# Mamba scan: first rows loaded ahead of later batches' stores, turned drives in three PSUM banks and three steps ahead, rings of four

### What is the reference?

```
delta = softplus(dt @ dt_proj.T + dt_b)              # (B, T, 128)
dA  = exp(delta[..., None] * A)                      # A: (128, 16)
dBx = delta[..., None] * Bmat[:, :, None, :] * xc[..., None]
h = h * dA_t + dBx_t                                 # over the 512 rows
y = einsum('bdn,bn->bd', h, C_t)                     # sum over 16 states
y = (y + xc * D_param) * silu(z)
```

### Which lines change?

- SP stores batch 0's rows, then streams the first steps (the smaller of 8 and the fifth B step, 6 with the new kinds), then stores the rows of batches 1 to 3, then streams the rest.
- Batch 0 has kinds of its own: 6 D, 2 G and 8 A instead of 4, 2 and 10. The other batches keep theirs.
- Batch 3's rows are copied by VectorE ahead of a_neg, and TensorE makes them ahead of the last time_step.
- Turned drives have three PSUM banks (4, 5, 7) and are turned three steps ahead; `scaled` and the decays of A steps are rings of four, and scale_drive runs four steps ahead.
- DX is turned in the batch's own sum bank, at n = 8, and kept at n = 13; skip(b) comes after it; copy_dx comes at n = 14, for batch 0 between decay(0) and decay(1).
- GpSimd's drives of G steps come three steps ahead; B columns of batch 3 are kept at step 6 instead of 8.

```diff
-KINDS = "DGAAADAADAGADAAA"
-STEPS_OF = lambda kinds: [k for k in range(NB * NS) if KINDS[k % NS] in kinds]
+KINDS = "DGDADADADAGADAAA" + 3 * "DGAAADAADAGADAAA"
+STEPS_OF = lambda kinds: [k for k in range(NB * NS) if KINDS[k] in kinds]
...
-    DECAY, A_BANK, DX_BANK, BT_BANK = (2, 3), (4, 5), 6, (2, 2, 2, 1)
+    DECAY, A_BANK, DX_BANK, BT_BANK = (2, 3), (4, 5, 7), 6, (2, 2, 2, 1)
...
-            return decay_sb[:, i % 3, :], A_STEPS[i - 3] if i >= 3 else None
+            return decay_sb[:, i % 4, :], A_STEPS[i - 4] if i >= 4 else None
...
-            for b in range(NB):
+            keep_rows(0)
+            first = min(AHEAD, B_STEPS[4])
+            for k in range(first):
+                stream(k)
+            for b in range(1, NB):
                 keep_rows(b)
-            for k in range(NB * NS):
+            for k in range(first, NB * NS):
                 stream(k)
...
-                if k + 2 in G_STEPS:
-                    drive(k + 2)
+                if k + 3 in G_STEPS:
+                    drive(k + 3)
...
             decay(0)
+            copy_dx(0)
             decay(1)
             keep_dxT(0)
             scale_drive(A_STEPS[0], range(TT))
-            keep_sel(NB - 1)
             for k in range(NB * NS):
                 b, n = k // NS, k % NS
                 if k >= 2:
                     decay(k)
-                if k == 2:
-                    copy_dx(0)
-                if n == NS - 5 and b < NB - 1:
+                if n == NS - 3 and b < NB - 1:
                     keep_dxT(b + 1)
-                if n == NS - 3 and b < NB - 1:
+                if n == NS - 2 and b < NB - 1:
                     copy_dx(b + 1)
-                ahead = k + 3
+                ahead = k + 4
...
             keep_bt(2)
+            v.wait_ge(sel_ready, NB)
+            v.wait_ge(sel_copied, NB - 1)
+            v.wait_ge(bt_turned, NB - 2)
+            v.wait_ge(rows_kept, 16 * (NB - 2))
+            v.tensor_copy(sel[(NB - 1) % 2], bank[0:ROWS, 6, :]).then_inc(sel_copied, 1)
             v.wait_ge(a_exp, 1)
...
             turn_b(2)
+            select(3)
             time_step(3)
-            select(3)
...
             def skip(b):
 
+                pe.wait_ge(dxt_ready, b + 1)
+                pe.matmul(bank[:, b % 2, :], dskip[:], XC[:, b, :], start=True, stop=False, skip_group_check=True)
+
+            def turn_dx(b):
+                pe.wait_ge(dx_ready, b + 1)
                 if b == 1:
                     pe.wait_ge(bt_ready, NB)
                 if b >= 2:
                     pe.wait_ge(yz_ready, b - 1)
-                pe.matmul(bank[:, b % 2, :], dskip[:], XC[:, b, :], start=True, stop=False, skip_group_check=True)
-
-            def turn_dx(b):
-                pe.wait_ge(dx_ready, b + 1)
-                pe.wait_ge(dxt_ready, b)
                 for t in range(TT):
-                    tr = pe.transpose(core.tiles(7)[:, t, :], DX[:, b, t * P:t * P + P], core.ident[:])
+                    tr = pe.transpose(core.tiles(b % 2)[:, t, :], DX[:, b, t * P:t * P + P], core.ident[:])
...
-                if a >= 2:
-                    pe.wait_ge(h_ready, LEAD + A_STEPS[a - 2] + 1)
+                if a >= 3:
+                    pe.wait_ge(h_ready, LEAD + A_STEPS[a - 3] + 1)
...
-                if k + 1 in A_STEPS:
-                    turn_drive(k + 1)
+                if k + 3 in A_STEPS:
+                    turn_drive(k + 3)
...
-                if k % NS == NS - 6 and k // NS < NB - 1:
+                if k % NS == NS // 2 and k // NS < NB - 1:
                     turn_dx(k // NS + 1)
```

More of the change, by code:

```diff
@@ L36 @@
 LEAD = 4
-KINDS = "DGAAADAADAGADAAA"
-STEPS_OF = lambda kinds: [k for k in range(NB * NS) if KINDS[k % NS] in kinds]
+KINDS = "DGDADADADAGADAAA" + 3 * "DGAAADAADAGADAAA"
+STEPS_OF = lambda kinds: [k for k in range(NB * NS) if KINDS[k] in kinds]
 A_STEPS, D_STEPS, G_STEPS, B_STEPS = (STEPS_OF(x) for x in ("A", "D", "G", "DG"))
-C_FILLS, B_FILLS = NB * NS // AHEAD, len(B_STEPS) // NB
+C_FILLS, B_FILLS = NB * NS // AHEAD, [len(B_STEPS[b::NB]) for b in range(NB)]
 LATE_EXPERTS = 8
@@ L249, in combine @@
     tiles = range(b * TT, b * TT + TT)
-    v.wait_ge(core.back_in[b], 16 * B_FILLS + 16 * TOPK * layer)
+    v.wait_ge(core.back_in[b], 16 * B_FILLS[b] + 16 * TOPK * layer)
     for k in range(TOPK):
@@ L716, in mamba @@
     c_sb, dbx = late_w1[:, 0:8, :], late_w1[:, 8:12, :]
-    b_sb, scaled, dxT, decay_sb = (late_w2[:, x:y, :] for x, y in ((0, 4), (4, 7), (7, 9), (9, 12)))
+    b_sb, scaled, dxT, decay_sb = (late_w2[:, x:y, :] for x, y in ((0, 4), (4, 8), (8, 10), (10, 14)))
     pads = core.w2all[:].rearrange("p e k n -> p (e k n)")[:, (LATE_EXPERTS + 4) * T:]
@@ L720, in mamba @@
     h = tabs[:, 0:4 * T].rearrange("p (i n) -> p i n", n=T)
-    kind = lambda k: KINDS[k % NS]
+    kind = lambda k: KINDS[k]
     before = lambda steps, k: sum(j < k for j in steps)
-    DECAY, A_BANK, DX_BANK, BT_BANK = (2, 3), (4, 5), 6, (2, 2, 2, 1)
+    DECAY, A_BANK, DX_BANK, BT_BANK = (2, 3), (4, 5, 7), 6, (2, 2, 2, 1)
     def decay_of(k):
@@ L985, in keep_dxT @@
                 act.wait_ge(dxt_turned, b + 1)
-                act.activation(dxT[:, b % 2, :], bank[:, 7, :], ACT.Identity).then_inc(dxt_ready, 1)
+                act.activation(dxT[:, b % 2, :], bank[:, b % 2, :], ACT.Identity).then_inc(dxt_ready, 1)
             def scale_drive(k, tiles):
@@ L992, in scale_drive @@
                     act.wait_ge(bt_ready, b + 1)
-                    act.wait_ge(adrive_ready, LEAD + a - 2)
+                    act.wait_ge(adrive_ready, LEAD + a - 3)
                 for t in tiles:
-                    ins = act.activation(scaled[:, a % 3, t * P:t * P + P], dxT[:, b % 2, t * P:t * P + P], ACT.Identity,
+                    ins = act.activation(scaled[:, a % 4, t * P:t * P + P], dxT[:, b % 2, t * P:t * P + P], ACT.Identity,
                                          scale=b_turned[:, b, t, n:n + 1])
@@ L1176, in scan @@
                     v.wait_ge(adrive_ready, LEAD + a + 1)
-                    driven = bank[:, A_BANK[a % 2], :]
+                    driven = bank[:, A_BANK[a % 3], :]
                 else:
@@ L1201, in _ @@
                     delta(b + 1, n // 2)
-                if k == 8:
+                if k == 6:
                     keep_bt(NB - 1)
@@ L1348, in turn_drive @@
                 pe.wait_ge(scaled_ready, LEAD + a + 1)
-                if a >= 2:
-                    pe.wait_ge(h_ready, LEAD + A_STEPS[a - 2] + 1)
+                if a >= 3:
+                    pe.wait_ge(h_ready, LEAD + A_STEPS[a - 3] + 1)
                 for t in range(TT):
-                    tr = pe.transpose(core.tiles(A_BANK[a % 2])[:, t, :], scaled[:, a % 3, t * P:t * P + P], core.ident[:])
+                    tr = pe.transpose(core.tiles(A_BANK[a % 3])[:, t, :], scaled[:, a % 4, t * P:t * P + P], core.ident[:])
                 tr.then_inc(adrive_ready, 1)
```

### Where does the old version spend its time?

The page is one execution under the profiler, slowest core; times in us unless marked ns, Lnnn a source line. Parts: engine busy times, 40 slices in busy tenths (PEclk is TensorE's granted clock), DMA queues, the critical chain, the costliest instruction groups (busy, mean ns, idle before and its releaser), DMA issues.

```text
span 790.1 us, 18436 instructions
## 1 busy us (share of the span) xinstructions
PE 631.8 (80%) x4645; PEld 443.3 (56%) x4645; DVE 501.3 (63%) x1485; ACT 414.6 (52%) x973; POOL 405.4 (51%) x482
## 2 busy tenths in 40 slices
PE   5975787788865699999287799999878746999990
PEld 2322333345552599999153355555446525999990
DVE  5646888786663266554378889898636632665544
ACT  2585779782420255656075567676653203656550
POOL 5205887885677154545267534344434671545550
PEclk9996999999996699999588599999999866999995
DMA  7307566656815322221618321211002163222215
GB/s 221 114 7 247 184 207 199 178 156 226 288 41 117 62 79 72 72 71 43 185 31 280 126 60 44 65 42 42 3 1 94 38 120 61 81 69 73 71 43 166
DMA packets 81706, 84.57 MB, mean 107 GB/s; under 512 B 14216, under 2 KB 59400, under 8 KB 81368
## 3 DMA queue, kind: packets, MB, share of 16 engines
q1 hardware_dynamic: 72536, 70.42, 30.3%
q0 software_dynamic: 5632, 11.58, 4.7%
q10 hardware_dynamic: 3456, 1.59, 1.2%
HBM read 61.01 MB, written 22.54 MB: 106 GB/s over the span
## 4 chain that ended last, share of the span: by engine, by line
PE 33%; DVE 5%; issue 3%; DMA 3%; POOL 2%; ACT 2%; SPq 2%; DVEq 0%; POOLq 0%; ACTq 0%
PE bank L661 7%; PE bank L670 6%; PE bank L2197 5%; PE bank L2128 3%; PE bank L2131 2%; DVE t_peak L1948 2%; PE bank L2173 2%; PE bank L2307 2%; POOL xrows L418 2%; PE bank L2298 2%; PE bank L654 1%; DVE X L255 1%; DMA xrows<-t_front,t_e_slot 1%; DMA work<-results 1%; SPq L1607 1%
## 5 line engine op out<-in xcount | busy, mean ns | idle before, releaser
L1948 DVE TENSOR_REDUCE t_peak<-bank 128x1 f32<-128x512 f32 (+2 forms) x192 | 103.9, 591 | 10.1 <-PE bank L2131 8.3
L1358 PE MATMUL bank<-UN,ident 128*128 128x512 f32 x128 | 71.2, 643 | 33.4 <-POOL UN L860 27.0
L860 POOL TENSOR_TENSOR UN<-m_tabs,w1all 128x512 f32<-128x512 f32 x64 | 84.6, 1336 | 21.0 <-DVE m_tabs L1187 18.1
L462 ACT ACTIVATE m_dx_tiles<-bank,m_e_b1all 128x128 f32<-128x128 f32 x224 | 63.8, 368 | 53.4 <-PE bank L661 53.4
L462 ACT ACTIVATE t_v_tiles<-bank,t_e_b1all 128x128 f32<-128x128 f32 x224 | 63.9, 368 | 52.0 <-PE bank L661 41.5
L426 POOL DMA_INDIRECT results<-m_XC,m_e_to_row x56 | 53.8, 962 | 66.4 <-DVE m_XC L577 61.4
L426 POOL DMA_INDIRECT results<-t_A,t_e_to_row x56 | 53.9, 962 | 65.8 <-DVE t_A L577 62.7
L567 DVE COPY UN<-w1all 128x512 f32 x112 | 48.0, 428 | 42.1 <-PE bank L661 34.7
L661 PE MATMUL bank<-m_XC,UN 128*128 128x128 f32 x448 | 60.9, 280 | 0.0
L670 PE MATMUL bank<-w2all,m_dx_tiles 128*128 x448 | 60.2, 278 | 0.6 <-DVE m_XC L577 0.6
L661 PE MATMUL bank<-t_A,UN 128*128 128x128 f32 x448 | 60.7, 280 | 0.0
(11 more groups left out here) (325 smaller groups left out, 1408.2 us busy)
## 6 DMA issues: line engine op xcount, KB each, us to landing
w1all<-bc_rows SPq DMA_DIRECT2D x64, 256.0 KB, 3.6
w1all<-in_e_w SPq DMA_DIRECT2D x6, 1024.0 KB, 11.4
w2all<-bc_rows SPq DMA_DIRECT2D x24, 256.0 KB, 3.9
work<-results SPq DMA_DIRECT2D x16, 256.0 KB, 5.1
m_dx_tiles<-xrows SPq DMA_DIRECT2D x56, 64.5 KB, 1.8
t_v_tiles<-xrows SPq DMA_DIRECT2D x56, 64.5 KB, 1.8
t_tabs<-stacks SPq DMA_DIRECT2D x32, 96.0 KB, 2.1
work<-stacks SPq DMA_DIRECT2D x32, 96.0 KB, 2.2
```

Source lines behind the costliest of these rows:

```text
L462: ins = act.activation(e.hid[:, mp, f * P:f * P + P], core.tiles(2 + mp)[:, f, :], ACT.Gelu, bias=row(e.b1all, x)[:, f:f + 1])
L860: g.tensor_tensor(hc[:, k % 4, :], h[:, k % 4, :], c_sb[:, k % AHEAD, :], ALU.mult).then_inc(hc_ready, 1)
L1358: pe.matmul(bank[:, b % 2, :], core.ident[:], hc[:, k % 4, :], start=False, stop=last, skip_group_check=True)\
L1948: v.tensor_reduce(peak[p][:, a, ss[0]:ss[-1] + 1, qt], bank[:, f, 0:len(ss) * w].rearrange("p (j n) -> p j n", n=w), AX_X, ALU.max).then_i ...
```

### What were the times without the change?

| | us |
|---|---|
| median of 3 runs | 790.9 |
| profiled execution | 791.88 |
| its span | 790.1 |
| start of scan 0 | 63.89 |
| start of scan 16, 32, 48 | 94.79, 124.45, 154.09 |
| start of gate(3) | 182.62 |

### Faster or slower?

The kernel now needs 3.6% less time.

The changed kernel takes 763.39 us in the median of four runs (761.67 to 763.93) against 791.03 us (790.47 to 794.76), a ratio of 0.9637 with a 95% interval of 0.9604 to 0.9671: 27.6 us less. The forecast was 763.5 us.

What follows compares the result with a forecast made beforehand. ScalarE was taken as the bound, stalled 4.99 us at keep_dxT behind TensorE's turn_dx. Gains of 28.2 us less 0.7 took the span from 790.1 to 762.6, median 763.5 us; forecast range 759 to 767 (chance 0.55), overall 758 to 777.

Steps and rivals of the forecast that it cites:

- Head: Before scan 0: first loads ahead of the later stores start scan 0 at 55.05 instead of 63.89, gain 8.8 us.
- The copy on VectorE at no cost, the store in time: Ahead of the stage: batch 3's copy fills a VectorE gap near 46.7, batch 1's store lands by about 42; cost 0.
- rival (c): Batch 1's store lands late behind ten loads, VectorE stands at the copy; 5 us late gives 768.5; (a) or (c) 0.25.
- Batch 0: Scan 0 to scan 16: VectorE's work from scan 2 sets the pace, scan 16 moves from 94.79 to 80.5.
- Batches 1 and 2: Stall gone, ScalarE bound by its own work: 24.4 us instead of 29.65 each, gain 10.5 us.
- The stall itself: ScalarE's 4.99 us idle ahead of keep_dxT, waiting for turn_dx; shifts of 6.6 us against 5.0 remove it.
- The waits for turned drives: VectorE's gaps behind turned drives, 10.8 us, follow from ScalarE's stall and from turning only one step ahead.
- Rings of four: In batches 1 and 2 the four `scaled` slots have their turns 2.5 to 3 us early, so ScalarE needn't wait.
- Batch 3 and the end: From scan 48 at 129.3: GpSimd becomes the bound, gate(3) at 154.4 instead of 182.62, 28.2 us in all.
- the allowance: Over the whole gain: three engines at 98% of their time will not fit without a gap, 0.7 us off.
- Rival (d): TensorE stays at 1.2 GHz through the stage: about 822 us; chance 0.04 with any other loss beyond the whole gain.
- The rule against it: VectorE's two-SBUF-input delta operations and GpSimd exclude each other: about 3 us less gain, 766.5, chance 0.1.

Runs made afterwards that it cites:

- u_order: The changed kernel with SP storing the rows of all four batches before the first load, VectorE's early copy staying: 763.82 us.
- u_copy: The changed kernel with ScalarE copying batch 3's rows after decay(0), the early loads staying: 765.38 us.
- n_norm: The changed kernel with ScalarE's eight first_norm activations moved from batches 1 and 2 to batch 3: 767.37 us.
- u_turn: The changed kernel with turn_dx back at n = 10, keep_dxT at 11 and copy_dx at 13: 773.14 us.
- u_lead: The changed kernel with TensorE turning a drive one step ahead instead of three: 776.45 us.
- u_rings: The changed kernel with `scaled` and the decays of A steps in rings of three instead of four: 766.45 us.
- n_vec: The changed kernel with first_norm moved to batch 3 and one D step (state 8) made an A step in batches 1 and 2: 768.55 us.

### Why was the prediction right, point by point?

- **Head (8.8 us).** Measured 10.68 - 1.89 = 8.79. The size was right, the cause was given to the wrong half: the prediction put it under the first loads going ahead of the later stores. u_order shows these worth 0.15 us as long as VectorE's early copy is there, u_copy the copy 0.65 as long as the early loads are; they are two remedies for one wait.
- **The copy on VectorE at no cost, the store in time.** Both as worked out: the copy took 0.68 us in a gap, and rival (c) had no part; loads went out from 31.00 to 36.7, the second store at 36.75.
- **Batch 0 (scan 16 at 25.45 us after scan 0).** 25.99, with 1.18 us of VectorE idle ahead of scan 2 where 1.3 were worked out. The rest is the delta operation at n = 7: by the distance of starts it takes 1.34 us, and 0.58 was counted. TensorE's half clock did no harm, and was shorter than assumed: granted 0.51 from 54 to 57 us, after TensorE had done 0.63 us of work from 49.97 to 53, and 1.00 again from 58.
- **Batches 1 and 2 (24.4 us each, bound by ScalarE).** 24.57, but the step "ScalarE is then bound by its work" failed: n_norm took 1.5 us from it without effect. The bound was VectorE, mis-sized at 23.9 us: its four delta operations were counted with 2.94 us together and take 3.71 by the distance of starts, the last alone 1.49 for 0.58. That ScalarE's 24.4 us, the wrong bound, lie within 0.2 us of VectorE's real 24.57 is luck. The stall itself went as said, and u_turn brings back 11.1 us.
- **The waits for turned drives** were called a follow-up of the stall and of the one-step lead together. u_lead separates them: the lead alone is worth 8.8 us, nearly as much as the stall.
- **Rings of four** were credited with keeping ScalarE free; u_rings shows 0.02 us. At this pace three are enough.
- **Batch 3 and the end (28.2 us added up, 27.5 after the allowance).** The stage is 27.67 us shorter. GpSimd is the last, as said: VectorE waits 4.34 us ahead of gate(3), and the prediction's numbers make it 154.4 - 129.3 - 20.5 = 4.6. From scan 48 to gate(3) it is 24.72 us for 25.1.
- **The sum.** By the prediction's terms the stage is 154.4 - 53.21 = 101.2 us, 101.9 with its allowance of 0.7, which had no row behind it; 101.74 was measured. The errors of the parts are +0.05, +0.54, twice +0.17 and -0.4 us. That the median is met to 0.1 us is luck: the kernel before alone moved by 5 us between sets of runs.
- **Rival (d)** was said to decide from two thirds of the full clock on; 22.4 of 29.7 us is three quarters. The clock of 1.00 in batches 1 to 3 rules it out either way.
- **The rule against it** was priced at 3 us less gain. GpSimd's share of the time rose to 98% and the delta operations did slow down, by 1.3 us per batch, of which about 0.7 is new: some 2 us in three batches. It was in the right direction and had more in it than the rows of before showed: in n_vec one operation lost 3.5 us. By the Trainium skill (SBUF — State Buffer, Who interferes with whom) the later of the two waits for the whole of the other's instruction. The DX operation at 90.81 agrees: it ends some 0.6 us after the drive that began before it; in n_vec, where it begins first, it is the drive that grows, to 1.73 us. The 4.20 us go beyond it: that wait spans several GpSimd instructions in a row, not one.

The parts undone one by one sum to 8.0 + 11.1 + 8.8 + 1.4 = 29.3 us, 1.6 more than the change's 27.7. How the parts overlap in that remainder was not tried. Nor were the third PSUM bank, GpSimd's drives three steps ahead and the earlier B columns of batch 3 undone by themselves.

### What carries over to other kernels?

When the largest idle time of a full engine is one stall per period, move the producer earlier and the consumer later in their queues and count both shifts against the stall; here 6.6 us against 5.0 predicted its end. Before crediting a gain to one edit, ask whether another edit of the same change removes the same wait. And where VectorE and GpSimd are both nearly full, count VectorE's operations with two SBUF inputs at the length that they have beside GpSimd (here up to 1.55 us, once 4.20), not at their 0.67 us alone; taking away a GpSimd operation that starts just before such a one can pay even when GpSimd is not the bound.

### What did the runs show that I had not expected?

How fast TensorE is ahead of the stage differs between executions, and with it where the stage starts. Windows from 26 to 30 us, first of the kernel before, then of the changed one, whose code up to there is the same:

```profile
26.00:30.00 4.00, 4.00 (x7) 1.02 (x6) 2.78 (x4) 1.27 (x2) 0.00 (x0) 0.57 0.37 77
```

```profile
26.00:30.00 4.00, 4.00 (x16) 2.08 (x16) 1.49 (x3) 3.27 (x7) 0.00 (x0) 1.00 0.36 70
```

At 0.57 (part of the stretch at 1.2 GHz) TensorE starts 7 matmuls in it, at 1.00 (2.4 GHz) 16. But only half of the 3.24 us comes from this stretch. TensorE earlier in the kernel before, then in the changed one:

```profile
14.52 3.58 PE L1275 MATMUL bank<-w2all,m_tabs 128*128 128x512 f32 x6
25.34 1.10 PE L1288 MATMUL bank<-m_XC,m_wstep 128*128 128x512 f32 x2 [1.94 <-issue]
```

```profile
13.79 2.74 PE L1282 MATMUL bank<-w2all,m_tabs 128*128 128x512 f32 x6
23.76 1.10 PE L1295 MATMUL bank<-m_XC,m_wstep 128*128 128x512 f32 x2 [1.93 <-issue]
```

The same matmuls start 1.58 us apart already, 0.84 of it from the group of six, which takes 3.58 us for 2.74 although the clock column reads 1.00 from 14 to 18 us in both. The other 1.66 us follow up to 30 us. In both executions TensorE had stood idle for 1.9 us just before; why its clock fell in only one of them is not shown.

Of the fourteen profiles, five had 1.00 from 26 to 30 us, these matmuls between 23.76 and 24.26 us and DX of batch 0 between 49.97 and 50.47; nine had 0.57 to 0.72, the matmuls between 24.62 and 25.34 and DX between 52.46 and 53.21. That is 2.0 to 3.2 us between executions, more than several of the edits are worth. For the spans it makes 27.67 + 3.24 - 0.51 = 30.4 us, the 0.51 being the difference behind gate(3); the medians, which take in other executions, differ by 27.6.
